# Who opens the gated accumulation, and in what order the queues work at chunk edges and first towers

### What is the reference?

```python
# x (2048,1024)  We (8,1024,1024)  Wg (4,8,1024)  Wt1 (4,512,1024)  Wt2 (4,512), all float32
expert_out = relu(einsum('bd,ehd->bhe', x, We))
gate       = softmax(einsum('bd,ted->bet', x, Wg), axis=1)
gated      = einsum('bhe,bet->bht', expert_out, gate)
h1         = relu(einsum('bht,tkh->bkt', gated, Wt1))
out        = einsum('bkt,tk->bt', h1, Wt2)
```

### Which lines change?

- VectorE opens every accumulation: ScalarE only applies the ReLU in place, and VectorE's weighing multiplies without adding where it opens.
- ScalarE's order in a step is new: at the first step of a chunk the ReLU of C11 comes after the copies copy_p5 and copy_v and after right_highs(at+3), and copy_p5 comes ahead of gate_exp.
- At edges 2 and 3 the low parts of S1 and S2 go from GpSimd to VectorE. At edge 1 GpSimd makes its four between the first weights' low parts, and VectorE makes those of A11 and S3 ahead of the weighing of C12.
- TensorE computes gate_logits after both halves of product 2, not between them.
- The raw buffers of later weights are numbered on by one slot; four weight loads of the later towers move behind the gathers of gated for units 11 to 14.

```diff
-LEFT_ORDER = ((A11, A21, A12, A22), (S1, S2, A11, S3, A12, A22, S4), tuple(range(7)), tuple(range(7)))
-LOW_BY_POOL = ((), (S1, S2, A22, S4), (S1, S2, S4, A22), (S1, S2, S4, A22))
-LOW_BY_DVE = ((A11, A21, A12, A22), (A11, S3, A12), (A11, A12, S3), (A11, A12, S3))
+LEFT_ORDER = ((A11, A21, A12, A22), (A11, S1, S2, S3, A12, A22, S4), tuple(range(7)), tuple(range(7)))
+LOW_BY_POOL = ((), (S1, S2, A22, S4), (S4, A22), (S4, A22))
+LOW_BY_DVE = ((A11, A21, A12, A22), (A11, S3, A12), (A11, A12, S1, S2, S3), (A11, A12, S1, S2, S3))
...
+        def slot(m):
+            return m % RING if m < FIRST else (m + OF_W22) % RING
...
@@ SyncE @@
-                    load(FIRST + 3)
+                    load(FIRST)
...
-                        load(FIRST + o)
+                        load(FIRST + 1 + o)
...
-                    load_after(operand(S, j) + 2 * RING)
+                    if operand(S, j) + 2 * RING < EXPERT_RIGHTS + RING:
+                        load_after(operand(S, j) + 2 * RING)
...
             for g in range(PRODUCTS, JOBS):
                 load_gt(g)
+                if PRODUCTS + 4 <= g < PRODUCTS + 8:
+                    load_after(EXPERT_RIGHTS + g - PRODUCTS)
@@ GpSimd @@
-            turn_of = {operand(STEPS, T3): [(1, j) for j in LOW_BY_POOL[1]]}
+            turn_of = {operand(STEPS, W21): [(1, S1), (1, S2)], operand(STEPS, T1): [(1, A22)],
+                       operand(STEPS, T3): [(1, S4)]}
             for c in range(2, CHUNKS):
-                turn_of[operand(c * STEPS - 1, T4)] = [(c, S1)]
-                turn_of[operand(c * STEPS, W11)] = [(c, S2)]
                 turn_of[operand(c * STEPS, T1)] = [(c, S4), (c, A22)]
@@ ScalarE @@
-            def open_gated(S, k, h, bank):
-                c, half = S // STEPS, S % STEPS // PAIRS
-                i, e = tile_and_expert(S, k, h)
-                act.wait_ge(chain, (c + 1) * 4)
-                if S:
-                    act.wait_ge(gated_out[i], (c * HALVES + half) * 16)
-                for t in range(TASKS):
-                    last = nc.scalar.activation(gated[:, i, t, :], bank[:, :], ACT.Relu,
-                                                scale=gate[:, i * TASKS + t, e:e + 1])
-                last.then_inc(opened, 1)
+            def relu_of(bank):
+                nc.scalar.activation(bank[:, :], bank[:, :], ACT.Relu).then_inc(relu_made, 1)
...
+                if S % STEPS:
+                    act.wait_ge(c11_added, step(S, 0))
+                    relu_of(bank_a[0])
+                    act.wait_ge(c11_added, step(S, 1))
+                    relu_of(bank_a[1])
+                    right_highs(at + 1)
+                    next_left(S, 1)
+                    copy_p5(S, 0)
+                    copy_p5(S, 1)
+                    right_highs(at + 2)
+                    next_left(S, 2)
+                    copy_v(S, 0)
+                    copy_v(S, 1)
+                    right_highs(at + 3)
+                    next_left(S, 3)
+                else:
+                    right_highs(at + 1)
                     for h in range(2):
                         act.wait_ge(c11_added, step(S, h))
-                        relu_or_open(S, C11, h, bank_a[h])
...
+                        copy_p5(S, h)
+                    right_highs(at + 2)
+                    gate_exp(S // STEPS)
+                    copy_v(S, 0)
+                    copy_v(S, 1)
+                    right_highs(at + 3)
                     for h in range(2):
-                        relu_or_open(S, C11, h, bank_a[h])
...
+                        relu_of(bank_a[h])
@@ TensorE @@
                 for h in range(2):
                     wait_seen(pe, S - 1, C12, h)
                     expert_job(S, 2, h, bank_e[h], True)
-                    if s == 0 and h == 0:
-                        gate_logits(c, other[0])
+                if s == 0:
+                    gate_logits(c, other[0])
@@ VectorE @@
             def weigh(S, k, h, bank):
-                if opens(S, k):
-                    return
...
+                elif S:
+                    dve.wait_ge(gated_out[i], (S // STEPS * HALVES + S % STEPS // PAIRS) * 16)
                 for t in range(TASKS):
                     acc, g = gated[:, i, t, :], gate[:, i * TASKS + t, e:e + 1]
-                    last = nc.vector.scalar_tensor_tensor(out=acc, in0=bank[:, :], scalar=g, in1=acc,
-                                                          op0=ALU.mult, op1=ALU.add)
+                    if opens(S, k):
+                        last = nc.vector.tensor_scalar(acc, bank[:, :], g, None, ALU.mult)
+                    else:
+                        last = nc.vector.scalar_tensor_tensor(out=acc, in0=bank[:, :], scalar=g, in1=acc,
+                                                              op0=ALU.mult, op1=ALU.add)
...
@@ VectorE, step 7 @@
                         x_sum(1, S3)
+                        left_lows(1, A11)
+                        left_lows(1, S3)
                     for h in range(2):
                         weigh(S, k, h, first_banks[k][h])
...
@@ VectorE, steps 15 and 23 @@
                     x_sum(c + 1, S4)
+                    left_lows(c + 1, S1)
...
+                if edge:
+                    left_lows(c + 1, S2)
                 add_c12(S, 0)
                 add_c12(S, 1)
```

More of the change, by code:

```diff
@@ L149, in mmoe_kernel @@
         bank_read = sem("bank_read")
-        opened = sem("opened")
         gated_out = [sem(f"gated_out{i}") for i in range(TILES)]
@@ L171, in mmoe_kernel @@
         for m in range(RIGHTS):
-            loads[m % RING] += 16 if m < EXPERT_RIGHTS else P // B * 16
-            came[m] = loads[m % RING]
+            loads[slot(m)] += 16 if m < EXPERT_RIGHTS else P // B * 16
+            came[m] = loads[slot(m)]
             heads.append(heads[m] + pieces(m))
@@ L177, in opens @@
             return S % PAIRS == 0 and k in ((C11, C21) if S < STEPS else (C11, C22))
-        order, relus, opened_by, last_of = {}, {}, {}, {}
+        order, relus, last_of = {}, {}, {}
         for S in range(ALL_STEPS):
@@ L184, in mmoe_kernel @@
                 for h in range(2):
-                    of = opened_by if opens(S, k) else relus
-                    of[S, k, h] = len(of) + 1
+                    relus[S, k, h] = len(relus) + 1
         lefts = {}
@@ L235, in wait_seen @@
         def wait_seen(engine, S, k, h):
-            if opens(S, k):
-                engine.wait_ge(opened, opened_by[S, k, h])
-            else:
-                engine.wait_ge(bank_read, relus[S, k, h])
+            engine.wait_ge(bank_read, relus[S, k, h])
         def wait_left_low(engine, c, j):
@@ L271, in load @@
             def load(m):
-                b = m % RING
+                b = slot(m)
                 if m >= EXPERT_RIGHTS:
@@ L434, in _ @@
                     pool.wait_ge(high_made, high(m, piece))
-                    nc.gpsimd.tensor_tensor(right_low[b][:, k, :], raw[b][:, k, :], right_high[b][:, k, :].bitcast(F32),
+                    nc.gpsimd.tensor_tensor(right_low[b][:, k, :], raw[slot(m)][:, k, :], right_high[b][:, k, :].bitcast(F32),
                                             ALU.subtract).then_inc(low_made, 1)
@@ L450, in right_highs @@
                     else:
-                        act.wait_ge(raw_in[b], came[m])
-                    nc.scalar.activation(right_high[b][:, k, :], raw[b][:, k, :], ACT.Copy).then_inc(high_made, 1)
+                        act.wait_ge(raw_in[slot(m)], came[m])
+                    nc.scalar.activation(right_high[b][:, k, :], raw[slot(m)][:, k, :], ACT.Copy).then_inc(high_made, 1)
             def left_highs(c, j):
@@ L524, in first_step @@
                     if k == C12:
-                        right_highs(operand(S + 1, OF_W11))
-                        right_highs(operand(S + 1, OF_W21))
+                        right_highs(operand(S + 1, 0))
                         if edge:
-                            for j in (S1, S2, A11, S3):
+                            for j in (A11, S1, S2, S3):
                                 left_highs(1, j)
-                        right_highs(operand(S + 1, OF_W12))
+                        right_highs(operand(S + 1, 1))
+                        if not edge:
+                            right_highs(operand(S + 1, 2))
                     if edge and k == C22:
+                        right_highs(operand(S + 1, 2))
                         left_highs(1, A12)
@@ L535, in first_step @@
                                                         h if k in (C11, C12) else 2 + h))
-                        relu_or_open(S, k, h, first_banks[k][h])
+                        relu_of(first_banks[k][h])
                 if edge:
@@ L561, in _ @@
                 next_left(S, 0)
-                if not opens(S, C11):
+                if S % STEPS:
[15 more added lines that the diff above has]
+                    right_highs(at + 1)
                     for h in range(2):
                         act.wait_ge(c11_added, step(S, h))
```

(33 more changed lines are left out.)

### What did one profiled run look like?

The page is one execution under the profiler, slowest core; times in us unless marked ns, Lnnn a source line. Parts: engine busy times, 40 slices in busy tenths (PEclk is TensorE's granted clock), DMA queues, the critical chain, the costliest instruction groups (busy, mean ns, idle before and its releaser), DMA issues.

```text
span 1718.3 us, 18894 instructions
## 1 busy us (share of the span) xinstructions
PE 1659.2 (97%) x7288; PEld 1370.3 (80%) x7288; DVE 1051.7 (61%) x1447; ACT 767.2 (45%) x916; POOL 1013.3 (59%) x280
## 2 busy tenths in 40 slices
PE   7999999979999999899999998999999979999999
PEld 6888888867888788778878876888788868888887
DVE  5677647772666477546656782566377947757551
ACT  3422332245555656465556564555655423222220
POOL 5444444466888787968887977888788510101000
PEclk9999999989999999999999999999999989999999
DMA  6565655575657655565675547558756875333320
GB/s 237 188 254 200 249 194 198 194 264 184 216 189 275 241 184 190 189 221 184 247 286 181 191 143 269 184 186 271 265 200 200 200 202 141 97 94 98 95 70 2
DMA packets 112826, 329.61 MB, mean 192 GB/s; under 512 B 9185, under 2 KB 76897, under 8 KB 77153
## 3 DMA queue, kind: packets, MB, share of 16 engines
q1 hardware_dynamic: 112736, 328.40, 56.4%
HBM read 261.23 MB, written 67.14 MB: 191 GB/s over the span
## 4 chain that ended last, share of the span: by engine, by line
PE 67%; POOL 4%; ACT 3%; DMA 3%; DVE 2%; issue 2%; SPq 0%; ACTq 0%; DVEq 0%
PE bank_b L611 12%; PE bank_b L613 12%; PE bank_b L615 12%; PE bank_e L611 6%; PE bank_e L613 6%; PE bank_e L615 6%; PE bank_a L611 4%; PE bank_a L613 4%; PE bank_a L615 4%; POOL right_low L435 3%; ACT gated L476 1%; DVE gated L847 1%; POOL left_low L419 1%; DMA blocks<-gated 1%; ACT right_high L452 1%
## 5 line engine op out<-in xcount | busy, mean ns | idle before, releaser
L435 POOL TENSOR_TENSOR right_low<-raw,right_high 128x2048 fp32r<-128x2048 f32 (+1 forms) x261 | 982.3, 3788 | 526.0 <-ACT right_high L452 526.0
L611 PE MATMUL bank_b<-right_high,left_high 128*128 128x512 f32 x1280 | 504.2, 394 | 35.2 <-ACT term L496 13.3
L613 PE MATMUL bank_b<-right_low,left_high 128*128 128x512 f32 x1280 | 502.6, 393 | 0.0
L615 PE MATMUL bank_b<-right_high,left_low 128*128 128x512 f32 x1280 | 502.3, 392 | 0.0
L452 ACT ACTIVATE right_high<-raw 128x2048 fp32r<-128x2048 f32 (+1 forms) x261 | 403.1, 1566 | 148.1 <-DMA raw<-we 81.0
L611 PEld LDWEIGHTS bank_b<-right_high,left_high 128*128 128x128 f32 x1280 | 243.1, 190 | 89.9 <-issue 23.4
L615 PEld LDWEIGHTS bank_b<-right_high,left_low 128*128 128x128 f32 x1280 | 242.9, 190 | 51.6
L613 PEld LDWEIGHTS bank_b<-right_low,left_high 128*128 128x128 f32 x1280 | 243.4, 190 | 50.4
L611 PE MATMUL bank_e<-right_high,left_high 128*128 128x512 f32 x640 | 251.3, 393 | 0.0
L613 PE MATMUL bank_e<-right_low,left_high 128*128 128x512 f32 x640 | 250.6, 392 | 0.0
L615 PE MATMUL bank_e<-right_high,left_low 128*128 128x512 f32 x640 | 250.4, 391 | 0.0
(11 more groups left out here) (55 smaller groups left out, 1124.7 us busy)
## 6 DMA issues: line engine op xcount, KB each, us to landing
raw<-we SPq DMA_DIRECT2D x103, 1024.0 KB, 5.4
raw<-spare SPq DMA_DIRECT2D x96, 1024.0 KB, 4.8
blocks<-gated SPq DMA_DIRECT2D x32, 1024.0 KB, 9.7
x_raw<-blocks SPq DMA_DIRECT2D x256, 128.0 KB, 2.8
spare<-raw SPq DMA_DIRECT2D x24, 1024.0 KB, 9.1
spare<-x_raw SPq DMA_DIRECT2D x8, 1024.0 KB, 8.5
raw<-wt SPq DMA_DIRECT2D x32, 256.0 KB, 5.0
x_raw<-x SPq DMA_DIRECT2D x6, 1024.0 KB, 9.3
```

Of the source, the lines that this page charges most:

```text
L435: nc.gpsimd.tensor_tensor(right_low[b][:, k, :], raw[b][:, k, :], right_high[b][:, k, :].bitcast(F32), ALU.subtract).then_inc(low_made, 1)
L611: nc.tensor.matmul(bank[:, :], lhs_high[:, k, :], right_high[b][:, k, :], start=opens and k == 0, stop=False, skip_group_check=not opens)
L613: nc.tensor.matmul(bank[:, :], lhs_high[:, k, :], right_low[b][:, k, :], start=False, stop=False, skip_group_check=not opens)
L615: last = nc.tensor.matmul(bank[:, :], lhs_low[:, k, :], right_high[b][:, k, :], start=False, stop=k == KQ - 1, skip_group_check=not opens)
```

### How long did it take before?

| what | us |
|---|---|
| median of 3 runs | 1719.75 |
| profiled execution | 1720.09 (span 1718.3) |
| TensorE busy | 1659.2 (97%), mean granted clock 0.985 |
| VectorE busy | 1051.7 (61%) |
| ScalarE busy | 767.2 (45%) |
| GpSimd busy | 1013.3 (59%) |
| a weighing (VectorE, L847) | 0.74 each, 896 of them |
| longest waits of TensorE outside the rows below | 9.7 (start, for right_low), 8.3 and 1.9 (edge 1, steps 7 to 8) |

### What was expected?

TensorE, busy 1659.2 of 1718.3 us, sets the time, so only waits and the half-speed stretches after them can be won: 25.6 + 8.9 + 10 + 1 + 10 = 55.5, less 3, is 52.5 us, giving 1667 us, range 1654 to 1690.

### Did it help?

Run time went down by 2.9%.

The kernel after took 1670.78 us (median of 4 runs, 1668.47 to 1672.83) against 1719.9 us: ratio 0.971, 95% interval 0.9692 to 0.9728, so 49 us less. The profiled execution has a span of 1671.0 us and a mean granted clock of 0.994, against 1718.3 us and 0.985.

What follows compares the result with a forecast made beforehand.

Steps and rivals of the forecast that it cites:

- the openings: TensorE's six waits for the copy of term behind ScalarE's four-fold openings of gated go, 4.3 us each, 25.6 us.
- edges 2 and 3: Chunk edges 2 and 3: GpSimd no longer makes S1 and S2, which removes its two waits, 8.9 us with clock.
- the towers: Deferring four weight loads lets the gather of gated for unit 7 start sooner, 10 us.
- edge 1: All left lows still pass GpSimd before the gate products, so the wait mostly moves: 1 us.
- new waits: Allowance for new small waits, 3 us taken off the 55.5 us sum.
- The way to the other side: VectorE late for product 6 at every opening, lows delay edges; eight 7 us waits give 1724 us; slower 0.03.
- VectorE on time: At opening steps VectorE, with 128 more operations, should pass C11 before product 6 needs its sum.
- The gate wait: Two waits, 9.0 us, for a store of gated; earlier GpSimd and product 2's second half win 10 us.

### Why was the prediction nearly right, and where it missed?

The forecast was 1667 us (1654 to 1690), a gain of 52.5 us; 1670.8 us was measured, a gain of 49. The cause of the gain is four kinds of wait of TensorE that went away, with the half-clock time behind them; by the traces 21.2 us at the openings, 13.5 us at edges 2 and 3, 11.7 us at the towers and 0.8 us at edge 1. The largest part, and the main cause, is the wait for ScalarE's copy of V.

That the sum came so near is in part luck. It had 4.4 us too much at the openings and 5.4 too much at edges 2 and 3 (18.9 forecast), against 1.7 too little at the towers and 3 us taken off for new waits. The way to the other side held a slip: eight waits of 7 us are 56, and with 2.1 us of clock each they are 72.8, so that case comes to about 1740 us and not 1724.

**Openings: right wait, size too large, engine not needed.** The claim was that TensorE's six waits of 2.2 us for the copy of V, behind ScalarE's eight operations of 0.69 us, would go, at 4.3 us each, 25.6 us. With ScalarE's openings only moved behind the copies the kernel took 1697.9 us, and with only the engine changed 1697.7 us, both against 1719.3: 21.5 us either way. Both cure the same six waits, since either takes the eight operations from ahead of the copy; what counted is what stood ahead of it in ScalarE's queue, and VectorE was not needed. The term mis-sized is the clock that follows a wait, taken from one stretch for all six: a wait inside a chunk cost 4.1 us and that behind edge 1 4.0, but those behind edges 2 and 3 only 2.4 each; behind edge 2 the granted clock stayed at 1.00.

**VectorE on time: right.** It was held that VectorE, with 128 more operations, would still have C11 weighed before product 6. No wait for that sum appears in the kernel after, nor with the engine changed alone, though an opening takes VectorE 0.743 us against ScalarE's 0.692.

**Edges 2 and 3: right in direction, credited to the wrong part.** The claim was 8.9 us because GpSimd no longer makes the low parts of S1 and S2, and 10 us at the gate wait; both together brought 13.5. With these low parts given back to GpSimd and nothing else changed, the kernel after took 1664.2 us, less than the 1670.8 with them on VectorE; the waits for GpSimd stayed away, and the edges gained 20.0 us. GpSimd had not been overloaded; it had stood idle for 7.1 us until ScalarE made the high part of S1. With that high part alone made earlier, the kernel before took 1710.9 us against 1719.9, and both waits of 2.3 us for GpSimd were gone; so the move to VectorE was not needed for that, and whether it alone would have done it was not run. The move to VectorE was a cost. Its subtraction, 1.21 us alone, took 5.62 us beside one of GpSimd's, VectorE fell behind, and the gate products waited 2.3 us for it at each of the two edges: 6.5 us by the traces. The forecast had 3 us for new small waits anywhere, and had named the low parts on VectorE as a danger to the edges; that danger came true, at this smaller size.

**The gate wait: right in the main.** It was said that an earlier GpSimd and the second half of product 2 would fill it. With the gate's second product put back between the halves, the kernel after took 1680.1 us against 1670.8, and the gate wait was 6.3 us. The earlier GpSimd gave little: with the high part of S1 made earlier in the kernel before, the wait went only from 9.0 to 7.4 us, as TensorE came earlier too.

**Edge 1: right that the wait moves, size not fixed.** It was to move for a gain of 1 us; 8.3 + 1.9 + 0.6 us became 2.8 + 5.0 us, and 0.8 us were won in the pair of traces compared. Over all traces with the old and the new order at this edge the means are 3.1 us apart. No run undid this part alone.

**Towers: right, a little small.** The gather for unit 7 was to come from behind four weight loads, for 10 us. With these loads deferred and nothing else changed, the kernel took 1708.8 us against 1719.3, and units 4 to 7 lost 11.7 us: a wait of 8.9 us and 2.8 us of clock.

### What carries over to other kernels?

When an engine waits for another, look what stands ahead of the wanted operation in the other's queue before moving work to a third engine: here two changes of ScalarE's order, each made alone, won 21 us and 9 us, and the low parts handed to VectorE cost 6.5. An engine that looks late may be waiting itself; its idle time, with what ended it, tells whether it needs less work or earlier input. A queue that issues transfers in program order should have those that are needed next ahead of those that are needed 30 units later.

### What did the runs show of the hardware?

A VectorE subtraction with both inputs in SBUF can take as long as the GpSimd instruction beside it: 5.62 us in place of 1.21. The Trainium skill, "SBUF — State Buffer", section "Who interferes with whom", says that a VectorE instruction with two SBUF inputs contends with a GpSimd instruction that reads SBUF, as its second input comes through a read interface that they share, and that such sharing is an exclusive lock. The trace agrees: the VectorE instruction, which started 1.1 us after GpSimd's, ended 1.1 us after it, about its own length. The weighings, with one input in PSUM, stayed at 0.74 us throughout.

Waits of the same length cost a different amount of clock. In the kernel before, at the opening wait of step 8 (408 to 416 us) and at that of step 16 (736 to 744 us), each of 2.2 us (busy us of PE, PEld, DVE, ACT, POOL, then clock):

```profile
408.00:412.00 4.00, 1.78 (x7) 1.27 (x6) 0.00 (x0) 4.00 (x7) 1.99 (x1) 0.92 0.89 338
412.00:416.00 4.00, 4.00 (x13) 3.10 (x13) 0.69 (x1) 0.73 (x1) 3.19 (x1) 0.66 0.58 219
736.00:740.00 4.00, 2.18 (x10) 1.48 (x8) 0.00 (x0) 4.00 (x8) 3.88 (x1) 1.00 0.60 254
740.00:744.00 4.00, 3.62 (x16) 3.01 (x17) 0.40 (x1) 2.62 (x3) 1.30 (x1) 1.00 0.75 258
```

After the first the granted clock fell for a while (0.66 on average between 412 and 416 us), after the second it stayed at 1.00: 20 matmuls against 26 in 8 us. The Trainium skill, "TensorE: Matmul & The Clock Gate", section "What's actually happening", has the clock at one of two levels, set by how busy the engine has been recently. The trace agrees on the levels (0.50 in the kernel before between 372 and 376 us, 1.00 in the rows of step 16); why these two waits differ is left open here. The price of a short wait is best taken from the stretch in question, not from another one.
